# Leaving out the 20 filler products between the scan and the first expert product

**Profile.** One profiled execution on the slowest core, in us unless ns is written; L12 is line 12 of the kernel. 1 busy time (PEld: TensorE's weight loads), 2 busy tenths in 40 slices (PEclk: granted clock), 3 DMA queues, 4 the chain that ended last, 5 costly groups with the idle time before them and its releaser, 6 DMA issues.

```text
span 400.6 us, 6271 instructions
## 1 busy us (share of the span) xinstructions
PE 377.0 (94%) x1810; PEld 291.2 (73%) x1810; DVE 283.6 (71%) x767; ACT 247.1 (62%) x466; POOL 249.6 (62%) x285
## 2 busy tenths in 40 slices
PE   8476899999989989999999999999999999999994
PEld 5442487766867867887787878787887787788882
DVE  3999466266598569766967695788569766957663
ACT  3899664447736765756575757557764757555451
POOL 4688756542567567855776576658557856656662
PEclk9959999999999999999999999999999999999998
DMA  8991000000770992694179329904981694199201
GB/s 201 164 192 24 1 2 0 2 0 26 212 164 19 193 215 56 156 212 86 35 175 211 62 67 218 195 8 106 199 170 28 143 210 101 33 206 211 57 2 27
DMA packets 33931, 43.96 MB, mean 110 GB/s; under 512 B 2845, under 2 KB 16352, under 8 KB 33896
## 3 DMA queue, kind: packets, MB, share of 16 engines
q1 hardware_dynamic: 31704, 42.50, 51.0%
q10 hardware_dynamic: 2192, 1.05, 1.3%
HBM read 40.90 MB, written 2.64 MB: 109 GB/s over the span
## 4 chain that ended last, share of the span: by engine, by line
PE 77%; DVE 8%; ACT 4%; issue 3%; POOL 2%; DMA 1%; POOLq 0%; SPq 0%; DVEq 0%; ACTq 0%
PE bank L1350 21%; PE bank L1352 20%; PE bank L1351 20%; PE bank L1267 2%; PE bank L1346 2%; PE bank L1284 2%; PE bank L1241 1%; PE bank L1261 1%; PE bank L1246 1%; ACT xn_all L603 1%; DVE gu_raw L1076 1%; PE bank L1334 1%; PE bank L1370 1%; DVE stats L763 1%; DVE bank L1062 1%
## 5 line engine op out<-in xcount | busy, mean ns | idle before, releaser
L547 POOL TENSOR_TENSOR act_lo<-gu_raw,act_hi 128x512 fp32r<-128x512 f32 x127 | 165.1, 1305 | 107.7 <-ACT act_hi L703 102.5
L1062 DVE TENSOR_TENSOR bank<-gu_raw,bank 128x512 f32<-128x512 f32 x128 | 88.4, 691 | 69.1 <-ACT gu_raw L710 38.1
L703 ACT ACTIVATE act_hi<-gu_raw 128x512 fp32r<-128x512 f32 x128 | 80.3, 627 | 54.9 <-DVE gu_raw L1076 52.9
L710 ACT ACTIVATE gu_raw<-bank 128x512 f32<-128x512 f32 x128 | 75.7, 591 | 54.3 <-PE bank L1352 54.1
L1350 PE MATMUL bank<-h_hi,w_hi 128*128 128x512 f32 x256 | 104.7, 409 | 1.1 <-DVE gu_raw L1076 1.0
L1352 PE MATMUL bank<-h_hi,w_lo 128*128 128x512 f32 x256 | 101.4, 396 | 0.0
L1351 PE MATMUL bank<-h_lo,w_hi 128*128 128x512 f32 x256 | 101.3, 396 | 0.0
L1350 PEld LDWEIGHTS bank<-h_hi,w_hi 128*128 128x128 f32 x256 | 48.2, 188 | 15.2 <-DVE gu_raw L1076 2.1
L1352 PEld LDWEIGHTS bank<-h_hi,w_lo 128*128 128x128 f32 x256 | 48.2, 188 | 11.5
L1351 PEld LDWEIGHTS bank<-h_lo,w_hi 128*128 128x128 f32 x256 | 48.2, 188 | 9.9
L1350 PE MATMUL bank<-act_hi,w_hi 128*128 128x512 f32 x128 | 51.2, 400 | 2.1 <-DVE gu_raw L1049 1.5
(11 more groups left out here) (165 smaller groups left out, 508.9 us busy)
## 6 DMA issues: line engine op xcount, KB each, us to landing
scan_in<-kept_w SPq DMA_DIRECT2D x16, 512.0 KB, 14.1
route_own<-kept_w SPq DMA_DIRECT2D x16, 512.0 KB, 13.6
x_all<-kept_w SPq DMA_DIRECT2D x14, 512.0 KB, 5.9
rows_room<-kept_w SPq DMA_DIRECT2D x14, 512.0 KB, 10.7
gu_raw<-_L_ffn_gate_up_proj_dram SPq DMA_DIRECT2D x4, 512.0 KB, 9.9
rows_room<-kept_w SPq DMA_DIRECT2D x8, 256.0 KB, 8.1
out_dram<-dn_raw SPq DMA_DIRECT2D x16, 128.0 KB, 2.5
x_all<-in_L_attn_x_dram SPq DMA_DIRECT2D x8, 128.0 KB, 4.7
```

Of the source, the lines that this page charges most:

```text
L547: g.tensor_tensor(act_lo[:, p % 4, :], act4[:, p % 4, :], act_hi[:, p % 4, :].bitcast(F32), ALU.subtract).then_inc(lo_done, 1)
L703: a.activation(act_hi[:, slot, :], act4[:, slot, :], ACT.Identity).then_inc(hi_done, 1)
L710: a.activation(silu_g[:, p % 2, :], bank[:, GATE_B[p % 2], :], ACT.Silu).then_inc(silu_done, 1)
L1062: v.tensor_tensor(bank[:, UP_B[p % 4], :], silu_g[:, p % 2, :], bank[:, UP_B[p % 4], :], ALU.mult).then_inc(gated_done, 1)
```

**Timings so far.**

| | us |
|---|---|
| median of 3 runs (lowest, highest) | 402.62 (400.87, 406.24) |
| the profiled execution, its own time | 402.35 |
| its span | 400.6 |
| mean granted TensorE clock, share of full | 0.984 |

**Reference program.**

```python
h = _layernorm(x) * (1 + ca) + sa
x = x + ga * attn(h)          # xn -> delta, B_t, gate; h = tanh(h * d_t @ A + b_t), 512 steps; y = hs @ C * gate + h
h = _layernorm(x) * (1 + cb) + sb
x = x + gb * ffn(h)
# ffn, over all tokens:
scores = softmax(h @ classifier.T)
w_full = 2.5 * scores where (scores + bias) is in the top 6, else 0      # 40 columns
out = h * w_full[:, 32:].sum(-1)
for e in range(32):
    gate, up = split(h @ Wgu[e].T)
    out += w_full[:, e] * (silu(gate) * up @ Wd[e].T)
```

**Modification.** The three calls between the scan and the experts go; the other calls of `keep_warm`, and all other instructions, stay.

```diff
             prepare_y(1, 1)
             pe.wait_ge(side_gate, N_GATES)
-            keep_warm(bank[:, UP_B[0], :], 12)
             prepare_zt(0)
-            keep_warm(bank[:, UP_B[0], :], 4)
             prepare_logits(0, 0)
-            keep_warm(bank[:, UP_B[0], :], 4)
             experts(0, 0, False, True, True)
```

**Outcome.** Change in run time: +0.57%.

| | before | without the 20 fillers |
|---|---|---|
| median of 22 runs each (lowest, highest), us | 402.83 (400.63, 406.24) | 404.75 (403.53, 407.08) |
| ratio, 95% interval | | 1.0057 (1.0042, 1.0073) |
| the profiled execution, own time / span, us | 402.35 / 400.6 | 406.06 / 404.3 |
| mean granted TensorE clock, profiled execution | 0.984 | 0.974 |

The account below looks back on a forecast made before the run. It took VectorE, ScalarE and GpSimd to bound the stage changed, TensorE from about 90 us on. A clock fall costing 2 us less 0.45 gives 404.1, a held clock 402.2; forecast 403.7 us, range 401.0 to 406.5.

Parts of the forecast that it names:

- The likeliest single case: Around the first expert passes: the clock falls, 2 us lost less 0.45 gained, about +1.5, or 404.1 us.
- The step that the clock would fall: Between transposes and expert passes: 2 us idle, then sparse work, brings 1.2 GHz at 87 or 88 us; 6 in 10.
- One reading under that chance: TensorE's earlier idle stretches: one of 3.82 us brought the clock to 1.2 GHz, one of 2.08 us did not.
- The price of the fall: First expert passes: some 4 us at half clock do the work of 2, costing 2 us.
- The direct gain of 0.45 us: Transposes ahead of the experts: without the twelve fillers they and the chain behind them start some 0.45 us earlier.
- the other branch: From the transposes to the end: if the clock holds, the earlier start is handed on and the result is 402.2 us.
- fill waits and give nothing: The two groups of four fillers, behind the twelve: removing them was claimed to give no direct gain.
- The forecast's way to a loss above 2%: Expert passes: clock low for 10 us, or falling twice so, each costing 5 us; 407 or 412 us; chance 0.04.

**Why the prediction was right in its range, and which terms and remarks it had wrong.**

The main cause of the measured loss is TensorE's clock. Without the 20 fillers it works sparsely between the scan and the experts (idle for 1.99 us ahead of the transposes and 0.87 us ahead of the logits), and the clock falls to 1.2 GHz just ahead of the first expert passes: in the trace it was down from 89.4 to 96.2 us, passes followed each other at 0.43 us in place of 0.23, and the 18 passes up to the routing weights took 6.81 us in place of 4.39. That is 2.42 us lost, against 0.42 gained at the start of the passes, 2.00 in sum; medians of 22 runs each are 404.75 and 402.83, 1.92 us apart.

- The predicted time was 403.7 us (401.0 to 406.5), no change by 2%; 404.75 lies inside. The likeliest single case was put at 404.1, with the clock fallen: 2 us for the clock less 0.45 for an earlier start. The same two terms measured 2.42 and 0.42.
- The step that the clock would fall, 6 chances in 10, held. The fall was put at 87 or 88 us and came at 89.4, in an execution that reached the stage 1.16 us later, so at 88.2 on the scale of before. Every one of the 22 runs shows a lower mean clock (0.970 to 0.979) than 47 of 58 runs of before (0.980 or more). Six in ten was low, if these mean clocks stand for this stage.
- One reading under that chance does not hold: that an idle stretch of 2.08 us leaves the clock up. It did in the trace of before. In the trace of the change the same wait, ahead of the same transposes at 40.2 us, lasted 2.09 us, and the clock was down from 41.6 to 45.0 us; in three of eight traces it fell there, with the same instructions up to that point. So the same stretch can go either way from one execution to the next.
- The price of the fall was put at 2 us and was 2.42 in the stage, since the clock stayed low for 5.3 us of passes (90.9 to 96.2) and not 4. This is the term of the sum that was mis-sized.
- That it is the clock and not the early start is shown in traces of two kernels that part them. With the twelve fillers kept and the other eight left out, the passes start no sooner, the clock fell (91.8 to 95.2 us), and they took 5.93 us; the kernel took 404.09 us against 402.52. With the twelve left out and the eight kept, the passes start 0.42 us sooner and the clock held in the profiled execution: that stretch took 11.43 us against 11.35, so the early start loses next to nothing in the stage. Its runs as a whole had a median of 403.93, at clocks from 0.986 down to 0.972. In mean times over the kernel before, these two and the change lose 1.4, 1.3 and 2.0 us, and half of their added time at 1.2 GHz is 1.5, 1.5 and 3.0 us.
- The Trainium skill, TensorE: Matmul & The Clock Gate, section "HAM oscillation — how this bites in real kernels", takes the cost of a cold array as the time at the low clock times (1 - 1.2/2.4). By that page's factor the 6.1 us more at 1.2 GHz in the mean of the runs would cost an estimated 3.0 us; 2.0 was measured. The early start gives 0.42 of that back where TensorE's passes end last, and part of the low time falls on waits (89.4 to 90.9 us holds no expert pass); the 6.1 us also rest on other runs of before than the 2.0 do.
- The direct gain of 0.45 us came in the change and only there. In its trace TensorE's slow passes ended last (VectorE had the routing weights ready at 95.70, TensorE came to them at 97.67), so the 0.42 us counted. What failed is the other branch, "if the clock holds, 402.2", which takes the gain as handed on. In four kernels whose passes start early at full clock (seven or eight fillers ahead of the transposes, or none, and always the two groups of four), the stretch from the y product to the routing weights took 11.36 to 11.43 us against 11.35 before. There the routing weights of batch 0 wait for VectorE and no longer for TensorE's passes: moved early, GpSimd's low part starts just ahead of VectorE's copy of two columns, and the copy takes 1.09 to 1.16 us in place of 0.14 and ends with GpSimd. The prediction took the slack there for granted; in the trace before it was 94.51 against 94.01, the end of VectorE's weights, 0.5 us.
- That this wait is a lock between the two engines is read from the coinciding ends in five traces, not shown by taking it away: writing the copy as a maximum of two inputs left it at 1.08 us. The Trainium skill, SBUF — State Buffer, section "Who interferes with whom", says that a VectorE instruction in a two-port mode, which a copy can enter, waits for a GpSimd instruction issued ahead of it, and that one with two inputs in this memory contends with a GpSimd instruction that reads there. By that rule the trace agrees, if the copy ran in such a mode, which no run here shows, and the edit could not have helped.
- The remark that the two groups of four "fill waits and give nothing" is true of the order of the work and wrong of the time: leaving out only these eight costs 0.33% (0.11 to 0.55).
- The forecast's way to a loss above 2%, a clock that stays low for 10 us or falls twice so, did not come: the longest low stretch around the experts' start in any trace was 6.8 us.
- Two things stay open. The kernels with seven or eight fillers, whose stage lost nothing in their traces, were still 0.9 to 1.2 us slower in the mean, of which half of their added low time is 0.5 to 1.3 us. And TensorE waits once more at 144 to 148 us, behind a transfer of batch 1's routing weights, for nothing to 1.96 us by the trace (1.49 before, 1.84 in the change); the prediction has no term for it, and what sets it is not known.

**What to carry to other kernels.**

Price filler products in two columns: what they hold up, and which clock the work behind them gets. Here twelve of them held up 0.4 us that nothing could use while the clock stayed up, and with all twenty in place the profiled execution had its first passes at 2.4 GHz, with none of them at 1.2. When a chain is moved forward, check which other engine sets the next meeting point, and how much slack it has, before the gain is put in the sum; and judge such a change on many runs with their mean clocks, since one profiled execution may show 3.7 us where the medians show 1.9. Before two single executions are compared end to end, take the difference apart by stage: here 1.16 us of the 3.7 lay ahead of the change and 0.55 behind it.

**What the runs showed of the hardware.**

- The clock fell with no idle stretch longer than 1.99 us around it (the change), and even with none longer than about 1 us (only the two groups of four left out: 0.87 and 0.92 us ahead of the logits and the first pass), while an idle stretch of 1.98 us followed by dense work did not bring it down in the profiled execution with only the twelve left out. The longest gap alone doesn't tell: these kernels differ in the work that stands around it.
- The same instructions can go either way: with an idle stretch of 2.08 or 2.09 us at 40 us in every trace, the clock fell behind it in three of eight.
- Once down around the experts' start it stayed so for 3.4 us (91.8 to 95.2, 99.7 to 103.1) or 6.8 us (89.4 to 96.2, 97.6 to 104.5).
- Products of a tile of zeros count as work for the clock: eight of them are all that parts the kernel before (14.8 us at 1.2 GHz in the mean of its runs) from the one without the two groups of four (17.7 us).
- A VectorE operation on 128x2 elements took 0.14 us free and up to 1.16 us when it was issued just behind a GpSimd operation of 1.26 us. In the trace of the change an aggregation by VectorE, started at 89.57 us beside the same GpSimd operation, took its usual 0.18 us.
